# Gathered stationaries, a threshold in PSUM and half sums for the inverse Walsh-Hadamard transforms of a two-layer spectral kernel

**Profiler page.** The page is one execution under the profiler, slowest core; times in us unless marked ns, Lnnn a source line. Parts: engine busy times, 40 slices in busy tenths (PEclk is TensorE's granted clock), DMA queues, the critical chain, the costliest instruction groups (busy, mean ns, idle before and its releaser), DMA issues.

```text
span 1149.3 us, 18480 instructions; the slowest of 8 cores (1136.6 to 1149.3 us)
## 1 busy us (share of the span) xinstructions
PE 983.3 (86%) x7876; PEld 846.9 (74%) x7876; DVE 601.3 (52%) x778; ACT 573.8 (50%) x699; POOL 197.0 (17%) x82
## 2 busy tenths in 40 slices
PE   3778803569969979999999999997997999999997
PEld 1333303456549979999999996556996999999997
DVE  0211111325545546676767687444564667676767
ACT  0212201227657635556666565557653556665654
POOL 0000111000000003223232343000001322323231
PEclk9999957779987877889999999998786889999999
DMA  8999999859969931333343457995981233334334
GB/s 227 293 273 269 235 203 198 174 119 205 207 139 233 246 107 58 127 110 135 126 139 124 136 158 185 209 206 141 238 225 36 94 128 116 138 124 135 127 132 147
DMA packets 87809, 190.28 MB, mean 166 GB/s; under 512 B 11152, under 2 KB 14640, under 8 KB 85680
## 3 DMA queue, kind: packets, MB, share of 16 engines
q1 hardware_dynamic: 77376, 170.87, 54.3%
q0 software_dynamic: 4224, 16.78, 7.4%
q10 hardware_dynamic: 6128, 1.45, 0.7%
HBM read 120.64 MB, written 68.44 MB: 165 GB/s over the span
## 4 chain that ended last, share of the span: by engine, by line
PE 55%; DMA 12%; ACT 5%; DVE 5%; issue 1%; SPq 1%; ACTq 0%; DVEq 0%
PE psum L711 19%; PE psum L745 10%; PE psum L729 10%; DMA normed<-image 6%; PE psum L718 6%; PE psum L661 6%; DMA over<-x 4%; ACT image L757 3%; PE psum L632 3%; PE psum L699 2%; DMA sign<-x 1%; ACT image L805 1%; DVE along_w L960 1%; ACT along_w L825 1%; DVE resid L987 1%
## 5 line engine op out<-in xcount | busy, mean ns | idle before, releaser
L863 POOL TENSOR_TENSOR over<-over,thr 128x1024 f32<-128x1024 f32 x62 | 164.9, 2660 | 730.9 <-ACT over L821 730.9
L711 PEld LDWEIGHTS psum<-wht_full,image 128*128 128x128 f32 x1024 | 231.5, 311 | 7.8 <-issue 4.6
L711 PE MATMUL psum<-wht_full,image 128*128 128x128 f32 x1024 | 229.2, 382 | 4.2 <-DVE image L944 4.2
L960 DVE TENSOR_TENSOR along_w<-psum,along_w 128x1024 fp32r<-128x1024 f32 x64 | 78.4, 1224 | 171.0 <-ACT along_w L825 171.0
L699 PE MATMUL psum<-mix,image 128*128 128x128 f32 x1024 | 144.2, 316 | 11.7 <-DVE image L944 6.6
L699 PEld LDWEIGHTS psum<-mix,image 128*128 128x128 f32 x1024 | 142.7, 230 | 12.9 <-DVE image L944 7.7
L745 PE MATMUL psum<-wht,along_h 128*128 128x256 f32 x1024 | 144.6, 296 | 7.0 <-DVE along_h L1000 7.0
L745 PEld LDWEIGHTS psum<-wht,along_h 128*128 128x128 f32 x1024 | 133.9, 205 | 8.4 <-DVE resid L987 6.7
L729 PE MATMUL psum<-wht,freq 128*128 128x256 f32 x1024 | 137.0, 289 | 0.0
L729 PEld LDWEIGHTS psum<-wht,freq 128*128 128x128 f32 x1024 | 131.3, 198 | 0.5 <-issue 0.4
L825 ACT ACTIVATE along_w<-psum 128x1024 fp32r<-128x1024 f32 x64 | 65.7, 1027 | 130.3 <-PE psum L711 130.3
(11 more groups left out here) (70 smaller groups left out, 1022.5 us busy)
## 6 DMA issues: line engine op xcount, KB each, us to landing
image<-x SPq DMA_DIRECT2D x16, 2048.0 KB, 28.1
resid<-normed SPq DMA_DIRECT2D x63, 512.0 KB, 3.7
y<-resid SPq DMA_DIRECT2D x63, 512.0 KB, 2.8
normed<-image SPq DMA_DIRECT2D x24, 1024.0 KB, 10.4
xin<-x SPq DMA_DIRECT2D x80, 256.0 KB, 7.3
image<-w_re POOLq DMA_DIRECT2D x4, 2048.0 KB, 21.0
image<-w_im POOLq DMA_DIRECT2D x4, 2048.0 KB, 22.5
over<-x SPq DMA_DIRECT2D x32, 256.0 KB, 7.4
```

The lines of the kernel that those rows point to most:

```text
L711: mm = pe.matmul(psum[:, bank + o, at:at + P], mixed[:, 2 * t + f, 2 * i + o, :], k["wht_full"][:, 0, 0:P], start=True, stop=True)
L863: pool.tensor_tensor(both, both, k["thr"][:, :].unsqueeze(1).broadcast_to([P, 2, 2 * W]), ALU.subtract).then_inc(over_made, 1)
L960: dve.tensor_tensor(along_w[:, 1, :], psum_of("fwd_w"), along_w[:, 0, :].bitcast(FP32), ALU.subtract).then_inc(copied[slot], 1)
```

**Starting point.**

| | us |
|---|---|
| median of 3 runs | 1147.47 (1140.44 to 1157.46) |
| span of the profiled execution | 1149.3 |
| PE busy | 983.3 (86%) |
| VectorE busy | 601.3 (52%) |
| ScalarE busy | 573.8 (50%) |
| GpSimd busy | 197.0 (17%) |
| PE busy in 500 to 600 us (in the steps) | 100.0 of 100, granted clock 0.98 |

**Computes.**

```python
# layer 0: low Fourier modes of x, mixed by complex weights, plus a 1x1 convolution
x_ft = jnp.fft.rfft2(x)                       # x: (16, 64, 256, 256) float32
x_spec = jnp.fft.irfft2(mix(x_ft[:, :, low_modes]))
h = gelu(x_spec + einsum('oi,bixy->boxy', conv_w, x) + conv_b + x)
h = group_norm(h, 32) * gn_w + gn_b
# layer 1: 2-D Walsh-Hadamard transform, channel mixing, soft threshold, inverse
f = fwht(fwht(h, axis=-1), axis=-2)
f = einsum('oc,bchw->bohw', Wq, f)
f = sign(f) * maximum(abs(f) - T, 0.0)        # T: (256, 256)
y = fwht(fwht(f, axis=-1), axis=-2) / (256 * 256) + h
```

**Change tried.** The 256-point transform is written as a 128-point matrix and a butterfly of the two halves. The basis loses its second half. ScalarE copies the stationaries of the next `fwd_w` into a contiguous buffer. The absolute value stays in the `fwd_h` slot of PSUM; VectorE subtracts the threshold there and writes the soft threshold to SBUF, and only then is the slot free. GpSimd (VectorE in the last step of an image) adds and subtracts the two height halves; `inv_h` and `inv_w` run on unsplit fp32 data. Between them ScalarE copies one half of the `inv_h` result and VectorE forms sum and difference with the other.

```diff
@@ tensor: fwd_w, fwd_h, inv_h, inv_w
+                        else:
+                            pe.wait_ge(step_gathered, b * (STEPS - 1) + i)
...
-                                    mm = pe.matmul(psum[:, bank + o, at:at + P], mixed[:, 2 * t + f, 2 * i + o, :],
-                                                   k["wht_full"][:, 0, 0:P], start=True, stop=True)
+                                    rows_of = mixed[:, 2 * t + f, o, :] if i == 0 else gathered[:, o, 2 * t + f, :]
+                                    mm = pe.matmul(psum[:, bank + o, at:at + P], rows_of, k["wht_full"][:, :],
+                                                   start=True, stop=True)
...
-                        pe.wait_ge(soft_split, b * STEPS + i + 1)
+                        pe.wait_ge(freq_made, 2 * (b * STEPS + i) + 2)
                         for o in range(2):
                             for t in range(2):
-                                for f in range(2):
-                                    for part in range(2):
-                                        at = 512 * o + W * f + P * t
-                                        mm = pe.matmul(psum[:, bank + o, H * t:H * t + H],
-                                                       freq[:, part, at:at + P], k["wht"][:, f, :],
-                                                       start=(f + part == 0), stop=(f + part == 2))
-                            if o == 0:
-                                mm.then_inc(first_inv_h, 1)
+                                for s in range(2):
+                                    mm = pe.matmul(psum[:, bank + o, H * t + P * s:H * t + P * s + P],
+                                                   freq[:, i % 2, s, o, P * t:P * t + P], k["wht_full"][:, :],
+                                                   start=True, stop=True)
...
+                        pe.wait_ge(*in_sbuf(b, "inv_h", i))
                         for o in range(2):
...
-                                for t in range(2):
-                                    for part in range(2):
-                                        at = 512 * o + H * t
-                                        mm = pe.matmul(psum[:, bank + o, W * r:W * r + W],
-                                                       along_h[:, part, at + r:at + H:2], k["wht"][:, t, :],
-                                                       start=(t + part == 0), stop=(t + part == 2))
+                                for s in range(2):
+                                    mm = pe.matmul(psum[:, bank + o, W * r + P * s:W * r + P * s + P],
+                                                   along_h[:, s, o, r::2], k["wht_full"][:, :],
+                                                   start=True, stop=True)
@@ scalar
-                        act.wait_ge(soft_made, b * STEPS + i + 1)
-                        act.activation(freq[:, 0, :], over[:, i % 2, :], ACT.Copy).then_inc(soft_high, 1)
...
-                        act.activation(over[:, i % 2, :], psum_of("fwd_h"), ACT.Abs).then_inc(abs_made, 1)
+                        act.activation(sign[:, i % 2, :], psum_of("fwd_h"), ACT.Sign)
+                        act.activation(psum_of("fwd_h"), psum_of("fwd_h"), ACT.Abs).then_inc(abs_made, 1)
...
-                        act.activation(sign[:, (step - 1) % 2, :], psum_of("fwd_h"), ACT.Sign
-                                       ).then_inc(copied[SLOT_OF["fwd_h"]], 1)
+                        if step + 1 < STEPS:
+                            act.activation(gathered.rearrange("p o m r -> p m o r"),
+                                           mixed[:, :, 2 * step + 2:2 * step + 4, :], ACT.Copy
+                                           ).then_inc(step_gathered, 1)
...
-                            act.activation(along_h[:, 0, one], psum_of("inv_h")[:, one], ACT.Copy
-                                           ).then_inc(along_h_high, 1)
+                        act.activation(first_t[:, :, :], halves_of("inv_h")[:, :, 0], ACT.Copy).then_inc(first_t_made, 1)
@@ gpsimd: the threshold goes, half sums come (vector does them for the last step)
+        def butterfly_f(engine, b, i):
+            engine.wait_ge(*in_soft(b, i))
...
+            for s, op in enumerate((ALU.add, ALU.subtract)):
+                engine.tensor_tensor(freq[:, i % 2, s], soft[:, :, 0], soft[:, :, 1], op).then_inc(freq_made, 1)
@@ vector
-                        dve.wait_ge(soft_high, b * STEPS + i + 1)
-                        dve.tensor_tensor(freq[:, 1, :], over[:, i % 2, :], freq[:, 0, :].bitcast(FP32),
-                                          ALU.subtract).then_inc(soft_split, 1)
+                    if 1 <= step <= STEPS:
...
+                        dve.wait_ge(abs_made, made)
+                        over = psum_of("fwd_h").rearrange("p (o q) -> p o q", o=2)
+                        dve.tensor_tensor(over, over, k["thr"][:, :].unsqueeze(1).broadcast_to([P, 2, 2 * W]),
+                                          ALU.subtract).then_inc(over_made, 1)
...
+                        dve.scalar_tensor_tensor(soft.rearrange("p o f w -> p (o f w)"), psum_of("fwd_h"), 0.0,
+                                                 sign[:, i % 2, :], ALU.max, ALU.mult
+                                                 ).then_inc(copied[SLOT_OF["fwd_h"]], 1)
@@ vector, after the low part of along_w and the result
-                        for o in range(2):
...
-                            dve.tensor_tensor(along_h[:, 1, one], psum_of("inv_h")[:, one],
-                                              along_h[:, 0, one].bitcast(FP32), ALU.subtract
-                                              ).then_inc(copied[SLOT_OF["inv_h"]] if o else first_along_h, 1)
+                        dve.wait_ge(first_t_made, b * STEPS + i + 1)
+                        second = halves_of("inv_h")[:, :, 1]
+                        dve.tensor_tensor(along_h[:, 0], first_t[:, :, :], second, ALU.add)
+                        dve.tensor_tensor(along_h[:, 1], first_t[:, :, :], second, ALU.subtract
+                                          ).then_inc(copied[SLOT_OF["inv_h"]], 1)
```

More of the change, by code:

```diff
@@ L166, in modes @@
         loads = [
-            (mix_sign[:, :], a["k_mix_sign"]), (t["wht_full"][:, :, :], a["k_wht"]),
+            (mix_sign[:, :], a["k_mix_sign"]), (t["wht_full"][:, :], a["k_wht"]),
             (t["group"][:, :], a["k_group"]), (inv_w[P - NY:, :], a["k_inv_w"]), (t["inv_h"][:, :], a["k_inv_h"]),
@@ L361, in make_constants @@
                                   ).then_inc(const_made, 1)
-                dve.tensor_copy(t["wht"][:, :, :], t["wht_full"][:, :, :])
+                dve.tensor_copy(t["wht"][:, :], t["wht_full"][:, :])
                 for n in range(X_BUFS - SHARED):
@@ L449, in images @@
         along_w = sb("along_w", [P, 2, UNIT], FP32R)
-        freq = sb("freq", [P, 2, UNIT], FP32R)
-        along_h = sb("along_h", [P, 2, UNIT], FP32R)
-        over = sb("over", [P, 2, UNIT])
+        gathered = sb("gathered", [P, 2, 2 * 2, P])
         sign = sb("sign", [P, 2, UNIT], BF16)
+        soft = sb("soft", [P, 2, 2, W])
+        freq = sb("freq", [P, 2, 2, 2, W])
+        first_t = sb("first_t", [P, 2, H])
+        along_h = sb("along_h", [P, 2, 2, H])
         resid = sb("resid", [P, 2, UNIT])
@@ L457, in images @@
             t.rearrange("p (f r w) -> p f r w", f=2, w=W)
-            for t in (over[:, 0], over[:, 1], sign.rearrange("p s q -> p (s q)").bitcast(FP32))]
+            for t in (gathered.rearrange("p o m r -> p (o m r)"), sign.rearrange("p s q -> p (s q)").bitcast(FP32),
+                      soft.rearrange("p o f w -> p (o f w)"))]
         parts = resid[:, 1, 0:2 * ROW_UNITS * 6].rearrange("p (u s) -> p u s", s=6)
@@ L478, in images @@
         along_w_high = sem("along_w_high")
-        abs_made, over_made, last_over_made = sem("abs_made"), sem("over_made"), sem("last_over_made")
-        soft_made, soft_high, soft_split = sem("soft_made"), sem("soft_high"), sem("soft_split")
-        first_inv_h, along_h_high, first_along_h = sem("first_inv_h"), sem("along_h_high"), sem("first_along_h")
+        step_gathered = sem("step_gathered")
+        abs_made, over_made, freq_made = sem("abs_made"), sem("over_made"), sem("freq_made")
+        first_t_made = sem("first_t_made")
         r_in = [sem(f"resid_in{n}") for n in range(2)]
@@ L535, in psum_of, with halves_of, in_soft @@
             return slot_cols(SLOT_OF[kind])
+        def halves_of(kind):
+            return psum_of(kind).rearrange("p (o t h) -> p o t h", o=2, t=2)
+        def in_soft(b, i):
+            return in_sbuf(b, "fwd_h", i)
+        def butterfly_f(engine, b, i):
+            engine.wait_ge(*in_soft(b, i))
+            if b * STEPS + i >= 2:
+                engine.wait_ge(*(in_psum(b, "inv_h", i - 2) if i >= 2 else in_psum(b - 1, "inv_h", STEPS - 2 + i)))
+            for s, op in enumerate((ALU.add, ALU.subtract)):
```

(68 more changed lines are left out.)

**After the run.** Faster: a run takes 5.6% less time than it did.

| | before | after |
|---|---|---|
| median, us | 1147.33 (1140.44 to 1157.46) | 1083.93 (1079.44 to 1084.94) |
| ratio of the times | | 0.9437, 95% interval 0.9381 to 0.9494 |
| span of the profiled execution, us | 1149.3 | 1081.0 |
| PE busy, us | 983.3 (86%) | 868.4 (80%) |
| VectorE, ScalarE, GpSimd busy, us | 601.3, 573.8, 197.0 | 602.6, 593.7, 182.6 |

The kernel became 5.6% faster. Beside the experiments further down the kernel before ran again, in 1141.45 us; against that the changed kernel's 1083.93 us would be 5.0% less. In some executions one die runs at a lower granted clock; such executions are in no ratio here, and where a trace is of one, it is read on the other die.

The account below looks back on a forecast made before the run. PE's 6.8 us a step would fall just below a serial loop of 7.1 us; steps of 7.1 to 7.3 us save 54 to 67 us, less a few microseconds for drain and slower VectorE: 1,092 us, range 1,066 to 1,130.

Parts of the forecast that it names:

- PE set the pace, and the strided stationaries were the cost: Step stage: PE runs without gaps, 8.15 us a step; contiguous fwd_w stationaries take about 1.3 us of PE time off.
- Inverse transforms "again about 2 us each, no gain": inv_h and inv_w: 8 fp32 matmuls of 128 columns replace 16 one-pass ones of 256, about 2 us each.
- TensorE would need 6.8 us a step: Step stage after the change: PE's own need, with fwd_w at 1.9 to 2.25 us, is 6.8 us a step.
- The serial loop outlasts PE, 7.1 to 7.3 us a step: Chain from fwd_h to the next fwd_h: 7.1 us with hand-overs, just outlasting PE; step 7.1 to 7.3 us.
- ScalarE 4.7 us a step: Step stage: ScalarE's work after the change, 4.7 us a step, stays below the serial loop.
- The saving per step, 0.85 to 1.05 us, 54 to 67 us in all: Step stage: each step 0.85 to 1.05 us shorter, over 64 steps 54 to 67 us.
- A few microseconds off for the drain: Drain: inverse units lose their two-part hand-over; with slower VectorE operations beside GpSimd, a few microseconds of gain go.
- GpSimd's half sums have slack: Step stage: GpSimd's half sums, about 2.7 us, have slack before inv_h.
- The way to no gain, a slow gather and slow in-place PSUM operations, then PE idle at a lower clock: Steps: these slow operations push the loop past 8.2 us; kernel about 1,165 us; no chance of its own given.

**Why the prediction was right, and which steps were off.**

**PE set the pace, and the strided stationaries were the cost: right, and the main cause of the outcome.** Before the change PE was never idle in a step, and `fwd_w`, the transform that takes image rows as its stationaries, took 3.31 of 8.15 us. With the stationaries copied into a contiguous buffer (the gather) it takes 1.78 us. Two kernels isolate it: the whole change without the gather ran at 0.9996 of the time before (0.9976 to 1.0015), and the gather alone, added to the kernel before, at 0.9555 (0.9527 to 0.9583), of the 0.9437 that the whole change gives. The Trainium skill, page "Advanced Engine Details and Errata", section "SBUF Cachelines", states that reads which touch a new 16-byte line at each access are penalised and that two hits per line are enough. By that rule the trace agrees: with a stride of 1 KB a load took 311 ns, contiguous 198 ns, and the stationaries of `inv_w`, every second fp32 word, 201 ns. The cost of the stride does not follow TensorE's clock: the strided loads had a median of 313 ns both at a granted clock of 0.81 and at 1.00, and `fwd_w` took 3.32 and 3.31 us, while the two inverse units together took 4.36 and 3.90 us.

**Inverse transforms "again about 2 us each, no gain": right for the outcome, a bit too high.** The two units, unsplit, take 3.59 us where PE does not wait, and took 3.9 us before. Alone this bought nothing, as the ratio of 0.9996 shows.

**TensorE would need 6.8 us a step: too high.** With Sign left out of most steps the step fell to 6.37 us with PE busy throughout. Two terms were mis-sized, both by the mixing stage's rate, a rate read partly at a granted clock of 0.81, where the steps after the change ran at 1.00: the inverse units, put at 3.9 us, took 3.59 us, and `fwd_w`, put at 1.9 to 2.25 us, took 1.78 us.

**The serial loop outlasts PE, 7.1 to 7.3 us a step: right in kind, just under its short end.** The loop is `fwd_h`, Sign and Abs on ScalarE, subtraction, soft threshold and the low part of `along_w` on VectorE, then the next `fwd_h`. It measured 7.02 us. With a second Sign in it the step grew by 0.92 us and the kernel gave back nearly its whole gain (1137.78 us, ratio 0.9968), though no engine was fully busy.

**ScalarE 4.7 us a step: too low, without effect.** The gather takes 2.01 us, twice the 1.02 us of a contiguous pass of the same size: a read of single words at a stride of 1 KB is dear for ScalarE too. The 4.7 us come out only with a gather at the price of a contiguous pass; with 2.01 us they become 5.7 us. This had no effect in the changed kernel: the gather lies after the high part of `along_w`, beside VectorE's work, and so outside the loop.

**The saving per step, 0.85 to 1.05 us, 54 to 67 us in all: too small in the steps, and the sum near in part by luck.** At full clock the step fell by 1.13 us. From the first to the last `fwd_w` of both images it is 77.0 us over 62 steps, 1.24 us each. Against the kernel that has all but the gather, with the clock at 0.99 to 1.00 in the steps of both, the gather accounts for 59.5 us of it. The step of that kernel is 0.15 us shorter than before, which makes some 9 us. The rest, some 8 us, is the granted clock: before, a step took 8.75 us in a stretch at 0.81 (905 to 935 us) and 8.15 us at 1.00; over 880 to 1,120 us the clock stood at 0.94, and after the change at 1.00 in 850 to 1,050 us.

This lower clock was that of the profiled execution and not a trait of the kernel before: the slowest core had a mean of 0.891 there. When the same kernel ran again, in 1141.45 us, it had 0.92 to 0.93 in the 16 executions that the ratios use, as in the kernel without the gather. The stretches outside the steps took 8.7 us back. The median fell by 63.4 us where the prediction had 55, and against the 1141.45 us it would be 57.5. So the larger saving in the steps was in part offset by a loss of 8.7 us that the prediction had as a few microseconds, and the clock of the profiled execution before is in neither of its terms.

**A few microseconds off for the drain: right.** From the last `fwd_w` to the end the kernel takes 5.4 us longer. `fwd_h` of the last step, the whole loop, the half sums and the inverse units stand in a row there, PE waits 1.2 to 3.3 us at each hand-over, and the granted clock over the last 17 us was 0.70 (0.89 over as many before), at which the last `inv_w` took 3.3 us instead of 2.2 us.

**GpSimd's half sums have slack: right.** The sums and differences of the two halves took 2.52 us on GpSimd in the steady step, PE never waited for them there, and no VectorE operation beside them was slower than alone.

**The way to no gain, a slow gather and slow in-place PSUM operations, then PE idle at a lower clock: did not come.** Abs from PSUM to PSUM took 1.02 us and the subtraction in PSUM 1.23 us, as their counterparts did. The gather was slow, as feared, but lies outside the loop. Nor did idle time cost clock: with the second Sign PE was busy for only 141.26 of 170.00 us (470 to 640 us), and the granted clock there was 1.00.

What the rest of the change is worth lies between 5 and 13 us, and only together with the gather. By the two ratios it is 0.0118 of the time, some 13 us, but they rest on two medians of the kernel before that are 6 us apart (1147.33 and 1141.45). The medians of the changed kernel and of the gather alone (1083.93 and 1088.80) are 4.9 us apart, their traces 6.4 us: 12.0 us less in the steps (220.5 and 220.3 against 225.9 and 226.9 us), 5.5 us more after the last `fwd_w`. With the gather alone ScalarE was busy for 159.07 of 170.00 us (130.59 in the changed kernel), and VectorE's split of two SBUF operands met GpSimd's subtraction; which of the two costs the 12.0 us is not shown.

**What to carry to other kernels.**

Where a matmul unit is held by its weight loads, look at the stride of the stationary: a copy of 2.01 us on an engine with slack saved 1.53 us of TensorE in each step. It pays where TensorE's granted clock is high: in a stretch at 0.52 the contiguous stationaries gained nothing (last section). Once the busiest engine is relieved, add up the serial chain from a unit to the same unit of the next step, through all engines: it set the new pace at 7.02 us while no engine was busy for more than 95% of it, and each pass taken out of it is worth up to its start-to-start time (0.92 us for a second Sign), down to TensorE's 6.37 us. Parts of one change should be tried apart: one of these carried at least four fifths of the gain, the others nothing by themselves.

**What the runs showed of the hardware.**

- VectorE's subtraction of two SBUF operands (128x1024 fp32) took 3.30 us when it started just behind GpSimd's, ending 1.08 us after it, and 1.21 us otherwise; GpSimd's own ranged from 2.35 to 3.52 us. The Trainium skill, page "SBUF — State Buffer", section "Who interferes with whom", states that a VectorE instruction with two SBUF inputs contends with a GpSimd instruction that reads SBUF. The trace agrees (1.21 against 3.30 us). With one input in SBUF and one in PSUM, after the change, VectorE's passes beside GpSimd's half sums stayed at 1.22 us.
- A stride of 1 KB doubled a ScalarE copy (2.01 against 1.02 us) and made a stationary load 1.6 times as long (311 against 198 ns). The strided load hardly changes with TensorE's clock: its median was 313 ns at a granted clock of 1.00 and 315 ns at 0.55 (415 to 419 us before the change). The contiguous one does: 192 ns at 1.00 and 333 ns at 0.52 (426 to 430 us after the change), so near the lower of the two levels (1.2 and 2.4 GHz) the gather gains nothing. The first row is a strided `fwd_w` before the change at 0.62 (423 to 427 us), the second a contiguous one after it at 0.52; at 1.00 they take 3.56 and 1.95 us.

```profile
423.12 3.60 PE L711 MATMUL psum<-wht_full,image 128*128 128x128 f32 x16
...
426.20 3.62 PE L732 MATMUL psum<-wht_full,gathered 128*128 128x128 f32 x16
```

- Two ScalarE passes of 1.02 us each started 0.92 us apart, so a pass costs 0.92 us in a chain of its own kind.
